# Streaming attention: order of VectorE's transposes and of the value products, and the layout of the turned probabilities

**Trace summary.** The page is one execution under the profiler, slowest core; times in us unless marked ns, Lnnn a source line. Parts: engine busy times, 40 slices in busy tenths (PEclk is TensorE's granted clock), DMA queues, the critical chain, the costliest instruction groups (busy, mean ns, idle before and its releaser), DMA issues. The chain is left out here.

```text
span 2886.4 us, 61854 instructions
## 1 busy us (share of the span) xinstructions
PE 2444.7 (85%) x23416; PEld 1893.7 (66%) x23416; DVE 1982.0 (69%) x4001; ACT 1255.2 (43%) x2509; POOL 731.3 (25%) x907
## 2 busy tenths in 40 slices
PE   7888898989898988897686889888866657999995
PEld 6666676767676767676575666666654226888883
DVE  6787787778777877777486767777755237666625
ACT  4444344444444444443273444444431125555553
POOL 1332233133313331333013444445300000001000
PEclk9999999999999999998798999999977778999996
DMA  6455455545555555544563666666637755444311
GB/s 223 179 205 180 150 196 205 205 171 194 206 197 185 187 205 201 184 168 175 213 230 111 237 241 233 233 233 243 211 132 307 302 191 193 126 129 133 110 31 42
DMA packets 179171, 540.96 MB, mean 187 GB/s; under 512 B 18012, under 2 KB 113457, under 8 KB 172737
## 3 DMA queue, kind: packets, MB, share of 16 engines
q1 hardware_dynamic: 176352, 528.52, 51.3%
q0 software_dynamic: 2304, 8.39, 0.8%
q10 hardware_dynamic: 224, 0.10, 0.0%
HBM read 356.76 MB, written 180.19 MB: 186 GB/s over the span
## 5 line engine op out<-in xcount | busy, mean ns | idle before, releaser
L496 PE MATMUL l0x_psum<-l0x_fast 128*128 128x512 f32 x1764 | 491.8, 418 | 98.4 <-DVE l0x_fast L715 95.8
L496 PEld LDWEIGHTS l0x_psum<-l0x_fast 128*128 128x128 f32 x1764 | 318.1, 192 | 230.4 <-DVE l0x_fast L715 115.3
L618 ACT ACTIVATE l0x_sbuf<-l0x_sbuf 128x896 f32<-128x896 f32 x224 | 234.4, 1047 | 505.5 <-DVE l0x_sbuf L732 505.5
L752 DVE STREAM_TRANSPOSE l0x_sbuf<-l0x_sbuf 128x896 f32<-128x896 f32 x224 | 387.2, 1768 | 0.1
L476 PE MATMUL l0x_psum<-l0x_fast 128*128 128x448 f32 x1344 | 318.1, 389 | 0.0
L1805 DVE CUSTOM_DVE_ANT_0 l3x_sbuf<-l3x_psum,key_bias,l3x_sbuf 128x896 f32<-128x896 f32 x224 | 249.0, 1150 | 93.0 <-PE l3x_psum L1649 76.5
L1735 ACT ACTIVATE l3x_sbuf<-l3x_psum 128x512 f32<-128x512 f32 x392 | 221.5, 599 | 178.9 <-PE l3x_psum L1667 172.2
L476 PEld LDWEIGHTS l0x_psum<-l0x_fast 128*128 128x128 f32 x1344 | 258.9, 199 | 23.8 <-issue 0.2
L869 POOL TENSOR_TENSOR l0x_sbuf<-l0x_sbuf 128x2 f32<-128x2 f32 x112 | 21.9, 196 | 929.9 <-ACT l0x_sbuf L631 928.8
L732 DVE CUSTOM_DVE_ANT_0 l0x_sbuf<-l0x_psum,l0x_sbuf 128x896 f32<-128x896 f32 x224 | 248.4, 1148 | 3.0 <-PE l0x_psum L511 2.9
L537 PE MATMUL l0x_psum<-l0x_sbuf 128*32 128x128 f32 x6272 | 211.0, 286 | 9.7 <-DMA l0x_sbuf<-turns 9.7
(11 more groups left out here) (778 smaller groups left out, 4405.7 us busy)
## 6 DMA issues: line engine op xcount, KB each, us to landing
turns<-l0x_sbuf SPq DMA_DIRECT2D x112, 896.0 KB, 3.7
l0x_sbuf<-turns SPq DMA_DIRECT2D x112, 896.0 KB, 4.8
turns<-l1x_sbuf SPq DMA_DIRECT2D x56, 896.0 KB, 3.8
l1x_sbuf<-turns SPq DMA_DIRECT2D x56, 896.0 KB, 4.9
last_keys<-ctx_high SPq DMA_DIRECT2D x112, 224.0 KB, 3.4
ahead<-in_L_ffn_W SPq DMA_DIRECT2D x18, 1024.0 KB, 11.4
experts<-in_L_ffn_W SPq DMA_DIRECT2D x18, 1024.0 KB, 12.1
l0x_sbuf<-in_ctxT SPq DMA_DIRECT2D x14, 896.0 KB, 7.6
```

The lines of the kernel that those rows point to most:

```text
L496: mm = pe.matmul(ps[:, :], x[:, c, t * T:(t + 1) * T], weights[w][:, c, :], start=(j == 0), stop=(j == len(products) - 1))
L618: act.activation(p, p, ACT.Exp, scale=-1.0, bias=self.negm[:, n % 2, 2 * pr + a:2 * pr + a + 1], accum_out=self.rs[:, m % self.RING, a:a + ...
L752: dve.transpose(self.blocks[:, j, :, a * CT:(a + 1) * CT, :].rearrange("p g t c -> p t g c"), self.p[:, a, :].rearrange("p (t r g) -> p t ...
```

**Old kernel.**

| | us |
|---|---|
| median of 3 runs | 2897.1 |
| lowest, highest | 2889.25, 2897.59 |
| the profiled execution's own time | 2888.14 |
| its span | 2886.4 |
| TensorE (PE) busy | 2444.7 |
| VectorE (DVE) busy | 1982.0 |
| ScalarE (ACT) busy | 1255.2 |
| GpSimd (POOL) busy | 731.3 |

**Task.**

```python
# first long attention (16 heads of 64); the second has 8 heads, layer norm on the context, a mask
kv = context @ w_kv                       # context: 12544 x 256
k, v = jnp.split(kv, 2, axis=-1)
q = _split_heads(x @ w_q)
k = _split_heads(k)
v = _split_heads(v)
dots = jnp.einsum('bhid,bhjd->bhij', q, k) * scale
attn = jax.nn.softmax(dots, axis=-1)
out = jnp.einsum('bhij,bhjd->bhid', attn, v)
...
out = jax.nn.relu(out @ w_out1) @ w_out2
```

**Change tried.** In `sp_gather` one read of `turns` becomes four, each for 32 partitions; the semaphore counts that wait for it become multiples of 64. In `dve_blocks` the input of the transpose is read contiguously (`t g r` in place of `t r g`), which permutes the key rows among partitions, as the reads then undo. VectorE's order becomes: accumulation of step m-3, keys, maxima, difference, blocks of step m, side statistics. TensorE and ScalarE take the values (and their eviction) ahead of all groups, and the side groups stand first among a step's groups.

```diff
@@ in __init__
             for n in range(NCH):
                 for t in range(CT):
-                    self.plan.setdefault(P * n + t // 2, []).append(("side", n * CT + t, 0))
+                    self.plan.setdefault(P * n + t // 2, []).insert(t % 2, ("side", n * CT + t, 0))
@@ sp_scatter, sp_gather
-        self.wait(sp, f"pT_in{j}", m // 2 * 16)
+        self.wait(sp, f"pT_in{j}", m // 2 * 64)
...
-        sp.dma_start(self.pT[:, j, :, :, :].rearrange("p i t c -> p i (t c)"),
-                     self.A["turns"][j].rearrange("(i r) (g e) -> (r g) i e", i=4, g=4)).then_inc(s.sem(f"pT_in{j}"), 16)
+        for g in range(4):
+            sp.dma_start(self.pT[32 * g:32 * g + 32, j, :, :, :].rearrange("p i t c -> p i (t c)"),
+                         self.A["turns"][j].rearrange("(i r) (g e) -> g r i e", i=4, g=4)[g]).then_inc(s.sem(f"pT_in{j}"), 16)
@@ pe_values
-            pe.wait_ge(s.sem(f"pT_in{m % 2}"), (m // 2 + 1) * 16)
+            pe.wait_ge(s.sem(f"pT_in{m % 2}"), (m // 2 + 1) * 64)
@@ pe (act is changed in the same way, with act_out and act_group)
-            front, back = self.split(m)
-            for use in front:
-                self.pe_group(pe, use)
             if m >= 2:
                 self.pe_values(pe, m - 2)
-            for use in back:
+            for use in self.plan.get(m, []):
                 self.pe_group(pe, use)
@@ dve_blocks
-                      self.p[:, a, :].rearrange("p (t r g) -> p t g r", t=CT, g=4)).then_inc(s.sem("blocks"), 1)
+                      self.p[:, a, :].rearrange("p (t g r) -> p t g r", t=CT, g=4)).then_inc(s.sem("blocks"), 1)
@@ dve
-        for m in range(self.M + 2):
-            if 0 < m <= self.M and not self.short(m - 1):
-                for a in range(2):
-                    self.dve_blocks(dve, m - 1, a)
+        for m in range(self.M + 3):
+            if m >= 3:
+                self.dve_acc(dve, m - 3)
...
             if m < self.M:
                 self.dve_max(dve, m, 0)
                 self.dve_max(dve, m, 1)
+                self.dve_diff(dve, m)
+                if not self.short(m):
+                    for a in range(2):
+                        self.dve_blocks(dve, m, a)
...
-            if m >= 2:
-                self.dve_acc(dve, m - 2)
-            if m < self.M:
-                self.dve_diff(dve, m)
```

More of the change, by code:

```diff
@@ L571, in pe @@
                 self.side.pe_sum(pe, m // self.P, self.pe_slot(pe, "sum", m // self.P, 0))
-    def split(self, m):
-        groups = self.plan.get(m, [])
-        return groups[:-1], groups[-1:]
     def act_context(self, act, n):
@@ L667, in act @@
                     self.act_exp(act, m, a)
-            front, back = self.split(m)
-            for use in front:
-                self.act_group(act, use)
             if m >= 2:
                 self.act_out(act, m - 2)
-            for use in back:
+            for use in self.plan.get(m, []):
                 self.act_group(act, use)
```

**Effect.** Run time went down by 5.2%.

The changed kernel takes 2745.77 us, median of 4 runs (2742.79 to 2747.27), against 2897.35 us before: a ratio of 0.9481, 95% interval 0.9462 to 0.95. The profiled execution's span is 2745.0 us. The forecast was 2764 us in a range of 2700 to 2830.

The account below looks back on a forecast made before the run. TensorE was taken to bound the two long attention stages, but not alone. Gains of 85, 20, 15 and 30 us make 150 us, less 17 us given back: 2897 - 133 is 2764 us, range 2700 to 2830.

Parts of the forecast that it names:

- The wait for the low keys: First long stage: value groups wait for VectorE, late from standing at the accumulation; about 85 of 98 us would go.
- The forecast's own example: One TensorE wait of 4.39 us for VectorE; six products behind it take 2.45 us, where undisturbed ones take 1.65.
- The turn: First long stage: values directly behind the scores let ScalarE evict before the turn, saving 20 of about 45 us.
- slow clock: TensorE's slow clock behind the gaps at the low keys and the turn: 15 us gained.
- The second stage: Second long attention stage: 30 of its 84 us of idle TensorE time would go.
- What is given back: Probabilities needed about 3 us earlier, four read issues for one, side tiles first: 17 us lost.
- Its own rival: Four reads land later and values wait for them: 1 us in each of 168 steps eats the gain; slower 0.05.
- a worse case: Values waiting for the reads 2 us more than the 1 us in each of 168 steps: near 3100 us.

**Why the prediction was right, and which of its steps were not.**

The forecast was 2764 us in a range of 2700 to 2830; the kernel took 2745.8 us. The direction was right, and so was the change that was to bring the gain: VectorE's order. What VectorE had stood for was named only in part. The sum came out near partly by luck, because terms that were too small on both sides cancelled.

**The main cause of the gain is VectorE's order.** In the kernel before, VectorE stood at the side statistics (for ScalarE's eviction and for the context rows from DRAM) and at the accumulation (for TensorE's turn of the output), and only then ran two transposes, 3.5 us, ahead of the low part of the keys and of the maxima. The change runs the transposes directly behind the maxima of their own step, in time in which VectorE had stood idle. With this reorder alone, and nothing else of the change, the kernel took 2673.2 us (ratio 0.9222): 222 us less than before, and 73 us less than the full change. VectorE's waits in the first stage for the eviction fell from 164.2 to 6.5 us, for the rows from 54.0 to 1.6 us, for the turn from 86.7 to 13.5 us. With the value products and their eviction moved alone it took 2916.7 us (1.0065), and with the contiguous transposes and the four reads alone 2895.9 us (1.0008).

**The rest of the change gives back more than it brings.** Four kernels lead, one part at a time, from VectorE's order alone to the whole change. From 2673.2 us, putting values and side groups first makes it 2716.7 us (43 us worse); contiguous input to the transposes, 1096 ns for 1768, makes that 2672.0 us (45 us better); four reads of 32 partitions for one of 128 make that 2745.8 us (74 us worse, with some 5 us of uncertainty between the two groups of runs). The 2672.0 us are no kernel to use: with contiguous input and a single read the probabilities meet the wrong values, and the time only serves as a price. Together, contiguous input and the four reads that it needs lose.

**The wait for the low keys.** Ahead of the value groups TensorE waited 98 us, nearly all for VectorE to take the low part of the keys. The forecast was that about 85 of them would go. In the changed kernel 1.3 us are left, so the size was right. The reason given was that VectorE is late because it stands at the accumulation until the previous turn. That held for the smaller part: 18.9 of the 95.8 us of waits for VectorE came behind such a stand, and 62.1 us behind a stand at the side statistics, for the context rows. The forecast's own example, a wait of 4.39 us, was of the second kind: VectorE stood 3.84 us for the rows and not at all at the accumulation. The move helped because the transposes now come ahead of both.

**The turn.** The forecast was that values directly behind the scores would give ScalarE time to evict before the turn, for 20 of some 45 us. The wait did fall, from 53.8 to 3.1 us in the first stage, but not for that reason. With the values moved alone it stayed at 52.9 us; with VectorE's order alone it fell to 7.0 us. ScalarE evicts behind its exponentials, which had waited 505.5 us for VectorE's maxima and waited 269.6 us with VectorE's order alone. The step that failed is the cause that it named.

**Busy time behind the gaps.** The forecast had 15 us of slow clock. TensorE's busy time in the first stage fell by 73.5 us (1214.6 to 1141.1) for the same products. The stage's mean granted clock rose from 0.95 to 0.97. The part below full speed, summed over the clock records, fell from 63.7 to 42.7 us, or from 54.1 to 28.7 us if only busy time counts; so about 25 us are the clock, and the rows don't say how the other 48 divide. The term was mis-sized by a factor of five, its clock part by less than two. With VectorE's order alone the part below full speed fell from 63.7 to 11.9 us, and the busy time by 67.8 us (to 1146.8): there most of it is the clock.

**The second stage.** The forecast was a gain of 30 of its 84 idle us. It became 6 us longer, 603 to 609. This is the step that failed outright. VectorE's order alone does bring 27 us there (576 us), so the mechanism reached it; the waits for the probabilities, 44.6 us before, 46.8 us with VectorE's order alone and 84.5 us in the full change, took that back. The clock went with them: 35.3 us below full speed before, 32.0 with VectorE's order alone, 60.4 in the full change.

**What is given back.** The forecast was 17 us for the earlier values, the four reads and the side groups. Its own rival had the right mechanism, that values would wait for the reads, at a price of 1 us in each of 168 steps. (The 3100 us that it gave for a worse case are 2764 us and 2 us in each step, not 2 us on top of the first.) TensorE's waits for the reads rose from 54.3 to 149.8 us, which is 0.6 us for each step. One read in place of four takes back 73.8 us, and the values between the groups, with the four reads kept, 38.3 us (2707.4 us). The two need not add up. The step that failed is this term: 95.5 us of new waits stand against the 17 us, more than five times as much.

**What stays open.** Whether the transposes would gain as much if they came ahead of the statistics only, or of the accumulation only, was not tried, so the shares of the two stands rest on the trace. The place of the side groups was never changed without the value products. A kernel that reads contiguously, uses a single read and still brings each row of probabilities to its value was not tried. Why the four reads take more of the engines' time was not taken apart: the number of completions, the 32 partitions that each one writes, and the order of the pieces in DRAM change together.

**What to carry to other kernels.**

Where an engine in a ring of engines waits twice in a step, read which waits they are from its own rows, and look at what it could have done in the first: moving ready work of its own there paid 7.8%, and the two large waits that vanished stood on lines that the move did not touch. When TensorE is the bound, don't pull a consumer of a DMA forward for tidiness: done alone it cost 0.65% here, and the waits that it removed came back at the next semaphores. And test the parts of a compound change apart, as here one part alone beat the whole by 73 us.

**What the runs showed of the hardware.**

A VectorE transpose of 128 x 896 float32 takes 1768 ns when its input is read with a step of 16 bytes and 1096 ns when it is read contiguously, with the output pattern unchanged. The Trainium skill, "SBUF — State Buffer", section "Door 1: The DMA port swizzle", says that SBUF is read in lines of 16 bytes and that an access stream needs two or more hits in a line to run at full rate. The measurement fits this: with a step of four float32 each access falls in another line. The same note counts steps of up to 4 float32 as free; the step of exactly four was not free here, and the measurement decides.

The same 896 KB, read back by four DMAs of 32 partitions each, took more of the 16 DMA engines than by one of 128: 1713 us in all for the changed kernel, 1709 us where the four reads stood in the old order, against 1481 to 1513 us with one read, or about 1.2 us for each of 168 steps ((1713 - 1513) / 168) in the new order and 1.4 us in the old one ((1709 - 1481) / 168).
Long waits of TensorE can be paid twice. In the changed kernel TensorE stands 5.13 us for the reads and the 56 value products behind the wait take 3.22 us, against 1.77 us in the next step (its timeline of PE):

```profile
507.06 3.22 PE L538 MATMUL l0x_psum<-l0x_sbuf 128*32 128x128 f32 x56 [5.13 <-DMA l0x_sbuf<-turns]
...
518.58 1.77 PE L538 MATMUL l0x_psum<-l0x_sbuf 128*32 128x128 f32 x56
```

The mean granted clock is 1.00 from 500 to 507 us, 0.58 in the four us behind the wait (between its two levels, 1.00 being 2.4 GHz and 0.50 being 1.2 GHz), and 1.00 again from 511 to 520 us.

The second stage, with 84.5 us of such waits, ran at a mean granted clock of 0.90, where it had 0.94 before.
